# Cross-attention outputs: VectorE instructions that write to the other 64 partitions, in place of 32 SBUF-to-SBUF transfers

## What was changed

The one multiply over 128 partitions that wrote OF becomes four multiplies over 64 partitions each. They place the two sides of both heads so that side 0 lies in `OF[:, par, 0]` and side 1 in `OF[:, par, 1]`; two of the four read 64 partitions and write the other 64. The transfers, Omv and the semaphore d_mv are gone, with the SyncE queue's waits for c_of and c_os. The two additions of `join` become one over 128 partitions.

```diff
@@ SyncE's loop over the iterations
-                if pair_iter(I):
-                    par = I % 2
-                    sp.wait_ge(c_of, pair_index(I) + 1)
-                    if pair_index(I) > 0:
-                        sp.wait_ge(c_os, pair_index(I))
-                    sp.dma_start(Omv[0:DH, :], OF[DH:P, par, 0, :]).then_inc(d_mv, 16)
-                    sp.dma_start(Omv[DH:P, :], OF[0:DH, par, 1, :]).then_inc(d_mv, 16)
                 if I >= ITERS - 2:
                     load_slot(5 + I - ITERS)
@@ VectorE, merge
                     dve.wait_ge(c_mg, I + 1)
-                    if pair_index(I) >= 2:
-                        dve.wait_ge(d_mv, 32 * (pair_index(I) - 1))
-                    ve.tensor_tensor(OF[:, I % 2, :, :], acc, scl[:, 1, :, :], ALU.mult).then_inc(c_of, 1)
+                    if pair_index(I) > 1:
+                        dve.wait_ge(c_os, pair_index(I) - 1)
+                    par, inv, lower, upper = I % 2, scl[:, 1, :, :], slice(0, DH), slice(DH, P)
+                    ve.tensor_tensor(OF[lower, par, 0, :], acc[lower, 0, :], inv[lower, 0, :], ALU.mult)
+                    ve.tensor_tensor(OF[upper, par, 0, :], acc[upper, 1, :], inv[upper, 1, :], ALU.mult)
+                    ve.tensor_tensor(OF[lower, par, 1, :], acc[upper, 0, :], inv[upper, 0, :], ALU.mult)
+                    ve.tensor_tensor(OF[upper, par, 1, :], acc[lower, 1, :], inv[lower, 1, :], ALU.mult).then_inc(c_of, 1)
@@ VectorE, join
-                dve.wait_ge(d_mv, 32 * m + 32)
+                dve.wait_ge(c_of, m + 1)
                 if m > 0:
                     dve.wait_ge(c_ol, m)
-                ve.tensor_tensor(OS[0:DH, :], OF[0:DH, par, 0, :], Omv[0:DH, :], ALU.add)
-                ve.tensor_tensor(OS[DH:P, :], OF[DH:P, par, 1, :], Omv[DH:P, :], ALU.add).then_inc(c_os, 1)
+                ve.tensor_tensor(OS[:, :], OF[:, par, 0, :], OF[:, par, 1, :], ALU.add).then_inc(c_os, 1)
```

More of the change, by code:

```diff
@@ L133, in perceiver_layer @@
             OF = xb("OF", [P, 2, 2, L])
-            Omv = xb("Omv", [P, L])
             OS = xb("OS", [P, L])
@@ L192, in perceiver_layer @@
         d_x = sem("d_x"); d_vec = sem("d_vec"); d_wq = [sem("d_wq0"), sem("d_wq1")]; d_wk = [sem("d_wk0"), sem("d_wk1")]; d_wv = sem("d_wv")
-        d_raw = sem("d_raw"); d_mask = sem("d_mask"); d_mv = sem("d_mv")
+        d_raw = sem("d_raw"); d_mask = sem("d_mask")
         s_ident = sem("s_ident"); s_zero = sem("s_zero"); s_vt = sem("s_vt"); s_vec = sem("s_vec"); s_rst = sem("s_rst")
```

## The program it belongs to

```python
q = ln_lat @ Wq
kv = jnp.concatenate([xn, ln_lat], axis=1) @ Wkv
k, v = jnp.split(kv, 2, axis=-1)
q, k, v = (to_heads(q), to_heads(k), to_heads(v))
weight = jnp.einsum('bhld,bhnd->bhln', q * scale, k * scale)
weight = jnp.where(full_mask[:, None, None, :], weight, neg)
weight = jax.nn.softmax(weight.astype(jnp.float32), axis=-1)
out = jnp.einsum('bhln,bhnd->bhld', weight, v)
out = out.transpose(0, 2, 1, 3).reshape(b, l, heads * dim_head)
return out @ Wout
```

## The kernel as it stood

| | before |
|---|---|
| device time, median of 3 | 880.55 us (879.76 to 883.33) |
| the profiled execution's own time | 881.18 us |
| its span in the trace | 879.4 us |
| PE busy | 846.4 us (96%) |
| DVE busy | 574.4 us (65%) |
| ACT busy | 440.6 us (50%) |
| POOL busy | 348.7 us (40%) |
| chain that ended last | PE 77%, DVE 8%, DMA 6%, issue 4%, ACT 3%, POOL 1% |

### Profiler output for the unedited kernel

The page is one execution under the profiler, slowest core; times in us unless marked ns, Lnnn a source line. Parts: engine busy times, 40 slices in busy tenths (PEclk is TensorE's granted clock), DMA queues, the critical chain, the costliest instruction groups (busy, mean ns, idle before and its releaser), DMA issues.

```text
span 879.4 us, 17390 instructions
## 1 busy us (share of the span) xinstructions
PE 846.4 (96%) x6331; PEld 787.1 (90%) x6331; DVE 574.4 (65%) x1530; ACT 440.6 (50%) x1023; POOL 348.7 (40%) x362
## 2 busy tenths in 40 slices
PE   3999999999999999999999999999999999998997
PEld 2989999999999999999999999999977689887885
DVE  7355556566586878755575665777777657656885
ACT  4565554645546465544545545445525424434552
POOL 5623624645353574646355344313301310003442
PEclk9999999999999999999999999999999999999999
DMA  7356336465566767766675664797577767932310
GB/s 220 130 174 202 112 136 222 162 212 212 203 241 229 258 221 238 249 214 216 231 239 191 235 218 154 269 345 248 187 274 301 307 244 285 349 133 96 96 49 25
DMA packets 71109, 183.04 MB, mean 208 GB/s; under 512 B 6336, under 2 KB 19568, under 8 KB 65008
## 3 DMA queue, kind: packets, MB, share of 16 engines
q1 hardware_dynamic: 70928, 181.90, 58.4%
q10 hardware_dynamic: 96, 0.02, 0.0%
HBM read 130.00 MB, written 50.86 MB: 206 GB/s over the span
## 4 chain that ended last, share of the span: by engine, by line
PE 77%; DVE 8%; DMA 6%; issue 4%; ACT 3%; POOL 1%; SPq 0%; DVEq 0%; ACTq 0%; POOLq 0%
PE pJ L1656 14%; PE pJ L1657 13%; PE pJ L1658 13%; PE pV L1786 7%; PE pS L1764 3%; PE pT L1772 3%; PE pS L1772 3%; PE pS L1656 2%; PE pT L1764 2%; PE pS L1657 2%; PE pS L1658 2%; DMA w_split<-wkst 2%; PE pX L1687 1%; PE pV L1656 1%; DMA WS<-w_split 1%
## 5 line engine op out<-in xcount | busy, mean ns | idle before, releaser
L1656 PE MATMUL pJ<-WV,XT 128*128 128x256 f32 x544 | 158.6, 292 | 0.1
L1657 PE MATMUL pJ<-WV,XT 128*128 128x256 f32 x544 | 153.8, 283 | 0.0
L1658 PE MATMUL pJ<-WV,XT 128*128 128x256 f32 x544 | 153.7, 283 | 0.0
L862 ACT ACTIVATE SP<-SP,xneg 128x768 f32<-128x768 f32 (+1 forms) x96 | 85.8, 896 | 120.7 <-DVE xneg L1239 120.7
L1656 PE MATMUL pJ<-XT,WK 128*128 128x384 f32 (+1 forms) x384 | 127.9, 333 | 6.4 <-issue 3.2
L1658 PE MATMUL pJ<-XT,WK 128*128 128x384 f32 (+1 forms) x384 | 125.9, 328 | 0.0
L1657 PE MATMUL pJ<-XT,WK 128*128 128x384 f32 (+1 forms) x384 | 125.9, 328 | 0.0
L1135 DVE TENSOR_TENSOR KT<-pJ,KT 128x384 fp32r<-128x384 f32 x96 | 51.0, 534 | 91.7 <-ACT KT L839 91.2
L1656 PEld LDWEIGHTS pJ<-WV,XT 128*128 128x128 f32 x544 | 104.1, 191 | 0.9 <-DVE KT L1135 0.4
L1657 PEld LDWEIGHTS pJ<-WV,XT 128*128 128x128 f32 x544 | 104.2, 192 | 0.0
L1658 PEld LDWEIGHTS pJ<-WV,XT 128*128 128x128 f32 x544 | 104.0, 191 | 0.0
(11 more groups left out here) (381 smaller groups left out, 2154.1 us busy)
## 6 DMA issues: line engine op xcount, KB each, us to landing
WS<-w_split SPq DMA_DIRECT2D x14, 2048.0 KB, 8.2
WV<-wv_split SPq DMA_DIRECT2D x20, 1024.0 KB, 7.5
WK<-wk_split SPq DMA_DIRECT2D x40, 512.0 KB, 4.4
w_split<-wkst SPq DMA_DIRECT2D x40, 512.0 KB, 3.5
w_split<-wvst SPq DMA_DIRECT2D x40, 512.0 KB, 4.0
XA<-w_split SPq DMA_DIRECT2D x4, 2048.0 KB, 13.0
xraw<-in_ctx SPq DMA_DIRECT2D x7, 768.0 KB, 6.3
wk_split<-WK SPq DMA_DIRECT2D x8, 512.0 KB, 4.1
```

The source lines that it names most:

```text
L862: ac.activation(SP[:, I % 2, h, 0:w], SP[:, I % 2, h, 0:w], ACT.Exp, bias=xneg[:, I % 2, h:h + 1], scale=XSC, accum_out=total).then_inc(c_ ...
L1656: te.matmul(dst, a(HI), b(HI), start=start, stop=False)
L1657: te.matmul(dst, a(HI), b(LO), start=False, stop=False)
L1658: return te.matmul(dst, a(LO), b(HI), start=False, stop=stop)
```

## A guess before measuring

TensorE was taken to bound the kernel: 6.9 us more VectorE time nearly all hidden, tail +0.72 - 0.77 us about zero, 0.3 us off in all, giving 880.2 us, no measurable change, range 877.5 to 882.8 us.

## On the chip

Change in run time: +0.70%.

The changed kernel takes 886.11 us (median of 9 runs, 884.70 to 891.73) against 880.55 us: ratio 1.0070, 95% interval 1.0053 to 1.0087. It is slower by 5.6 us, outside the range that was given. The profiled execution took 884.70 us, its span is 882.9 us.

What follows compares the result with a forecast made beforehand.

Steps and rivals of the forecast that it cites:

- Nearly all hides under TensorE: In the 16 iterations, 6.9 us of added VectorE time mostly stays hidden; some tenths may show in the crowded stretch.
- 6.9 us more VectorE time over 16 iterations: Merge and join: five 64-partition instructions at about 0.285 us, 1.43 us against 1.00 us, so 0.43 us more per iteration.
- The transfers are mostly not worth their own time: In the 16 iterations, the 32 transfers cost nothing where nobody on TensorE waits for them; only the tail exposes the transfer.
- 0.3 us off for the tail and the freed queue: Tail sum about zero, plus a few tenths from weight loads no longer queued behind transfers on SyncE: 0.3 us off in all.
- An instruction over 64 partitions costs as one over 128: Merge and join: each of five instructions priced by the 64-partition rows, about 0.285 us, as the free size is 128.
- the two about cancel: Tail: TensorE's wait on XA's low part grows 0.72 us, its 0.77 us wait for OT goes; the sum is about zero.
- The way to the other side: Crowded iterations: the extra 0.43 us or stretched multiplies delay low parts that free pJ; half of 6.9 us shows, 884.0 us.
- a stretch to 1.36 us: Merge: multiplies might be stretched like the slowest OS half, 1.36 us; named within the case of 884.0 us.

Runs made afterwards that it cites:

- the first four experiments: SyncE's waits put back in the changed kernel (887.05 us); multiply cut into four in the kernel before (889.48); GpSimd's split cut in the changed kernel (881.73) and the kernel before (878.80).

## Review

### Why the prediction was wrong

**The main cause.** The change puts four VectorE multiplies in place of one, at a point of VectorE's order where TensorE soon waits for what comes behind: the low parts of keys and values. (Every float32 product is made from a high and a low part; VectorE makes the low one by reading TensorE's output buffer, and so frees that buffer.) With the one multiply put back in the changed kernel (the crossing of the two sides left out) the time was 877.1 us, 4.2 us under the kernel before beside it; with the four it is 886.1 us, 5.6 us over. The step from one multiply to four thus costs about 9.8 us (5.6 + 4.2), and eats what the rest of the change brings. The kernel before with nothing changed but that one multiply cut into four, none of them crossing, took 889.5 us, 8.8 us more.

**The step that failed: "Nearly all hides under TensorE".** The prediction had summed 6.9 us more VectorE time over 16 iterations (the instructions concerned took 5.8 us more) and let some tenths of it show, because most of TensorE's stream there had no gap. A stream without gaps shows that nothing was late, not how late it might become. In place of some tenths, 5.6 us showed, and that is what is left of the 9.8 us after the gain from the rest of the change. There were two parts to these 5.6 us (the 9.8 us were not divided):

- The plain delay. Four multiplies of 0.28 to 0.29 us take 0.7 us longer than one of 0.42 us. GpSimd splits pieces of weights into high and low parts at the same time. With this split cut to 8 of 512 columns in the 16 iterations, so that every multiply was short, the changed kernel was still 2.9 us slower than the kernel before with the same cut (881.7 against 878.8 us), with six waits of TensorE on the values' low parts, of up to 0.6 us each.
- GpSimd. With the whole split the difference is 5.6 us, so about 2.6 us come from meeting it (between 1.8 and 4.8 us by the interval of the 5.6 us alone). In the worst iteration the four multiplies took 3.9 us, one for each of four GpSimd instructions, and TensorE idled 2.23 us. The stretching, taken as the time above the medians over the 16 iterations, did not grow; its place changed. Before, 0.8 us of it lay on the multiply and 5.5 us on the two additions of the join, which stand behind a first low part of the keys; after, 4.1 us lay on the multiplies, ahead of that low part, and 1.1 us on the addition. The Trainium skill, "SBUF — State Buffer", section "Who interferes with whom", says that a VectorE instruction with two SBUF inputs contends with a GpSimd instruction that reads SBUF, while one with at most one SBUF input, outside its two-port modes, does not. The trace agrees: in the kernel before, the merge's multiply with two SBUF inputs ran up to 1.5 us, the addition behind it, which reads one input from pV in PSUM, never over 0.42 us (duration ns min/median/max):

```profile
L1269 DVE TENSOR_TENSOR Oacc<-Oacc,scl x32: 407/415/1515, 170.2 to 650.5; 128x256 f32<-128x256 f32 x32
L1270 DVE TENSOR_TENSOR Oacc<-Oacc,pV x32: 420/420/422, 170.7 to 651.0; 128x256 f32<-128x256 f32 x32
```

**"The transfers are mostly not worth their own time".** Perhaps missed as well: without the 32 transfers between partitions, with one multiply and the single addition, 4.2 us are gained, where the prediction took 0.3 us off for the tail and the freed queue. Before, the two additions of the join met GpSimd (1.36 and 0.67 us from 297.7 us on); VectorE then worked on without a wait until the low part of the values at 306.6 us, for which TensorE idled 1.28 us. With one multiply and one addition TensorE had no such wait. It had none either in the kernel before with GpSimd's split cut, transfers and both additions kept, which took 1.9 us less than without the cut (878.8 us). So part of the 4.2 us can be fewer meetings with GpSimd; how much belongs to the transfers and how much to one addition in place of two was not separated.

**What held.** An instruction over 64 partitions costs as one over 128 with the same columns: 0.283 to 0.290 us by median for both. In the tail behind the last merge TensorE's wait for the low part of tile XA grew by 0.88 us (0.72 forecast), and the wait of 0.77 us for the split of the attention output went; the two about cancel, as was said. The way to the other side was named rightly, low parts delayed by longer and stretched multiplies; it was priced at half of 6.9 us (884.0 us), which lies beyond the stated range (up to 882.8 us) and yet within the 0.5% that got a chance of 0.85; all slowdowns over 0.5%, of which this is one at 0.6 to 0.7%, got 0.07. The prediction itself named a stretch to 1.36 us, on an addition; four instructions in a row, each of which can be stretched, were not priced.

**Not the cause.** SyncE's queue, which in the changed kernel no longer waits for the merge and the join: with these waits put back and no transfers, 887.1 us, 0.7% over the kernel before, as the changed kernel is. Writing to the other 64 partitions: with the multiply cut into four that write the partitions they read, the loss is there and larger (8.8 us).

**The one other place that was tried is worse.** With the four multiplies moved behind the keys' low parts the time rose to 899.0 us: TensorE's waits on the low parts of keys and values fell from 5.9 to 1.5 us, but it then waited 10.4 us ahead of the transposes that need the softmax's reciprocals, which VectorE makes right behind the new place; and its granted clock fell to 0.95 from 250 to 360 us. Whether another place would hide them was not tried.

### What to carry to other kernels

Before work moves onto an engine that is 65% busy, find what the busiest engine takes from it next, and how much that may be late: a stream without waits tells nothing of its slack. Count instructions and columns rather than partitions, since cutting a 128x256 multiply into four of 64x128 takes 1.14 us instead of 0.42. Where VectorE reads two SBUF operands beside a busy GpSimd, look at the maxima of a row, not only at its median, and at which instruction stands behind the one that may be stretched.

### What the runs showed of the hardware

VectorE and GpSimd can fall into step: in one iteration four multiplies in a row each ended 0.14 or 0.15 us behind one GpSimd instruction, the first three when the next one had already started, so that 1.2 us of work took 3.9 us beside GpSimd's 4.0. Cutting one instruction into four let it meet four instructions there. In the profile's other 15 iterations at most one of the four was stretched by over 0.05 us.

TensorE's granted clock fell after the wait of 2.23 us. Windows of the changed kernel (length, busy time and instructions of PE, PEld, DVE, ACT and POOL, then the granted clock, DMA share and GB/s):

```profile
296.00:301.00 5.00, 2.77 (x24) 2.53 (x24) 4.93 (x8) 2.71 (x9) 3.46 (x4) 1.00 1.01 318
301.00:304.00 3.00, 3.00 (x19) 3.00 (x18) 2.97 (x9) 0.00 (x0) 0.00 (x0) 0.61 0.99 363
```

A granted clock of 0.61 over 3 us is a mixture of the full level, 2.4 GHz, and the half one, 1.2 GHz. Successive 128x256 matmuls start 0.21 us apart from 301.68 to 304.87 us, where it was 0.12 before the fall; over these 15 steps that costs 1.4 us, an estimate, beside the 2.4 us by which the waits from 250 to 420 us grew. So it adds to the profiled execution's loss, but the loss doesn't need it: with SyncE's queue made to wait again as before, and no transfers, the profile has a granted clock of 1.00 from 250 to 360 and from 560 to 680 us, and the kernel is as slow. Over all runs the core's mean granted clock was 0.9942 in the changed kernel (nine runs) and 0.9965 in the kernel before beside the first four experiments (18 runs). By that the clock would be at most some 2 us of the 5.6, an estimate (0.0023 of 886 us); no run separates it.
